# Turning the normalised tokens with transposing transfers from SyncE instead of TensorE and ScalarE

**Trace summary.** One profiled execution on the slowest core, in us unless ns is written; L12 is line 12 of the kernel. 1 busy time (PEld: TensorE's weight loads), 2 busy tenths in 40 slices (PEclk: granted clock), 3 DMA queues, 4 the chain that ended last, 5 costly groups with the idle time before them and its releaser, 6 DMA issues.

```text
span 3304.1 us, 43009 instructions; the slowest of 8 cores (3297.0 to 3304.1 us)
## 1 busy us (share of the span) xinstructions
PE 2975.4 (90%) x14086; PEld 1347.2 (41%) x14086; DVE 1966.0 (60%) x2783; ACT 1503.8 (46%) x1906; POOL 40.0 (1%) x55
## 2 busy tenths in 40 slices
PE   0000999999999999999999999999999999999999
PEld 0000444444444444444444444444444444444444
DVE  0456765657484765657484765657484765657481
ACT  0034645536272635536271635536271735536271
POOL 1002000000000000000000000000000000000000
PEclk9999999999999999999999999999999999999999
DMA  9494424334251424334251524334251524334241
GB/s 151 157 278 103 144 89 132 109 99 144 77 167 57 151 89 133 107 102 141 80 166 55 153 89 132 108 101 140 83 166 52 157 86 134 106 102 125 85 120 42
DMA packets 190705, 389.19 MB, mean 118 GB/s; under 512 B 20852, under 2 KB 21109, under 8 KB 190088
## 3 DMA queue, kind: packets, MB, share of 16 engines
q1 hardware_dynamic: 188216, 377.71, 36.7%
q0 software_dynamic: 2272, 8.72, 2.1%
HBM read 353.12 MB, written 48.23 MB: 121 GB/s over the span
## 4 chain that ended last, share of the span: by engine, by line
PE 90%; SPq 4%; DVE 2%; ACT 2%; DMA 1%; issue 0%; DVEq 0%; ACTq 0%
PE PA L275 27%; PE PA L292 27%; PE PA L239 7%; PE PV L325 7%; PE PV L239 7%; PE PK L239 7%; PE PA L308 3%; PE PA L282 3%; SPq L796 3%; ACT stg L658 2%; DVE pm L531 1%; SPq L813 1%; PE PK L231 1%; PE PA L301 1%; PE PA L248 1%; DMA xld<-xd 1%
## 5 line engine op out<-in xcount | busy, mean ns | idle before, releaser
L275 PE MATMUL PA<-xn_ct,ring 128*128 128x512 bf16 x4096 | 972.0, 379 | 0.0
L292 PE MATMUL PA<-wpj,h 128*128 128x512 bf16 x4096 | 904.9, 379 | 0.0
L275 PEld LDWEIGHTS PA<-xn_ct,ring 128*128 128x128 bf16 x4096 | 399.0, 97 | 489.4
L292 PEld LDWEIGHTS PA<-wpj,h 128*128 128x128 bf16 x4096 | 399.4, 98 | 476.4 <-issue 0.4
L511 DVE TENSOR_TENSOR gt<-gt,PV 128x512 f32<-128x512 f32 x128 | 88.0, 687 | 678.1 <-PE PV L325 373.8
L692 ACT ACTIVATE h<-PA,vec,scl 128x512 bf16<-128x512 f32 x512 | 378.0, 776 | 163.1 <-PE PA L282 160.1
L646 ACT ACTIVATE gt<-PA,scl 128x512 f32<-128x512 f32 x128 | 86.2, 686 | 753.9 <-PE PA L301 753.7
L456 DVE TENSOR_TENSOR_SCAN ext<-vw,ext,PK 128x512 f32<-128x512 f32 x128 | 163.9, 1281 | 225.5 <-PE PK L239 211.7
L239 PE MATMUL PA<-xr,ring 128*128 128x512 bf16 x1024 | 225.5, 381 | 25.3 <-DVE xr L428 25.3
L239 PE MATMUL PV<-xv,ring 128*128 128x512 bf16 x1024 | 241.9, 379 | 0.0
L239 PE MATMUL PK<-xk,ring 128*128 128x512 bf16 x1024 | 241.8, 379 | 0.0
(11 more groups left out here) (91 smaller groups left out, 2646.6 us busy)
## 6 DMA issues: line engine op xcount, KB each, us to landing
ring<-wfc_s SPq DMA_DIRECT2D x512, 256.0 KB, 2.6
xld<-xd SPq DMA_DIRECT2D x64, 512.0 KB, 5.7
ring<-wr_s SPq DMA_DIRECT2D x128, 256.0 KB, 2.9
xres<-xd SPq DMA_DIRECT2D x128, 256.0 KB, 2.6
ring<-wk_s SPq DMA_DIRECT2D x128, 256.0 KB, 2.5
ring<-wv_s SPq DMA_DIRECT2D x128, 256.0 KB, 2.5
y<-xres SPq DMA_DIRECT2D x128, 256.0 KB, 2.0
stg<-w_wfc SPq DMA_DIRECT2D x8, 2048.0 KB, 53.9
```

Of the source, the lines that this page charges most:

```text
L275: t = e.matmul(p, w[:, cb * 128:(cb + 1) * 128], xn_ct[:, o:o + 512], start=(cb == 0), stop=False)
L292: e.matmul(p, h[:, fb * 512 + tb * 128:fb * 512 + (tb + 1) * 128], wpj[:, o:o + 512], start=(fb == 0), stop=False)
```

**Timings so far.**

| what | value |
|---|---|
| time, median of 3 | 3311.37 us (3309.19 to 3711.0) |
| profiled execution | 3305.66 us, span of its slowest core 3304.1 us |
| PE busy | 2975.4 us, 90% of the span; 9 tenths or more in each slice but the first four |
| DVE / ACT busy | 1966.0 us (60%) / 1503.8 us (46%) |
| DMA | 389.19 MB, mean 118 GB/s |
| chain that ended last | PE 90%, SPq 4%, DVE 2%, ACT 2%, DMA 1% |
| granted TensorE clock | 0.996 to 1.000 on the 8 cores |
| from issue to landing | store `y<-xres` 2.0 us (256 KB), slab `ring<-wr_s` 2.9 us (256 KB) |
| one chunk | `middle` starts at 1075.73 us and again at 1261.23 us |

**Reference program.**

```python
xn = _layernorm(x, axis=-1)                       # x: (16, 4096, 1024)
# recurrent branch
xx = jnp.pad(xn, ((0, 0), (1, 0), (0, 0)))[:, :-1, :]
xk = xn * time_mix_k + xx * (1.0 - time_mix_k)    # xv, xr alike
k = jnp.einsum('btc,dc->btd', xk, Wk)             # v, r alike
rwkv = sigmoid(r) * wkv(time_decay, time_first, k, v)
s = jnp.einsum('btc,dc->btd', rwkv, Wo)
# feed-forward branch, 1024 -> 4096 -> 1024, weights rounded to 8 bits, rank 16 side path
h = gelu(qat_lora_linear(xn, W_fc, b_fc, A_fc, B_fc))
g = silu(qat_lora_linear(h, W_proj, b_proj, A_proj, B_proj))
x = x + s * g
```

**Change tried.** The 32 transposes of a chunk leave TensorE, and the 4 copies out of PSUM leave ScalarE. SyncE issues 32 transposing transfers a chunk instead, from `xnn` straight to `xn_ct`, all behind the next chunk's first 8 weight slabs and ahead of the current chunk's 8 stores. What waited for the copies (`middle`, the first `mix`) waits for all 32 transfers. In the first chunk they are issued ahead of the first slabs. The rows of `xn_ct` grow from 514 to 528 elements, so that each target begins on 32 bytes.

```diff
-XW = TC + 2
+XW = TC + 16
...
-                def turn(c, tb):
-
-                    e.wait_ge(v_xn, 4 * c + tb + 1)
-                    if tb >= 2:
-                        e.wait_ge(a_T, 4 * c + tb - 1)
-                    elif c > 0:
-                        e.wait_ge(v_e1, 8 * (c - 1) + 7 + tb)
-                    for cb in range(CB):
-                        t = e.transpose(bank_t(tb)[:, cb * 128:(cb + 1) * 128],
-                                        xnn[:, tb * 1024 + cb * 128:
-                                            tb * 1024 + (cb + 1) * 128], s_eyeb[:, :])
-                    t.then_inc(pe_T, 1)
...
                 def middle(i):
                     p = open_a(use_mid(i))
-                    e.wait_ge(a_T, 4 * (i + 1))
+                    e.wait_ge(q_T, 16 * 32 * (i + 1))
...
                 def key_value(i, db):
                     if db == 0:
                         e.wait_ge(v_mv, 8 * (i + 1))
-                    if db >= 2:
+                    if db >= 2 or i > 0:
                         e.wait_ge(v_e1, 8 * i + db - 1)
...
                     project(i, 0)
-                    if ahead:
-                        turn(i + 1, 0)
                     middle2(i)
-                    if ahead:
-                        turn(i + 1, 1)
                     project(i, 1)
                     project_end(i, 0)
                     project_end(i, 1)
                     output(i, 0)
-                    if ahead:
-                        turn(i + 1, 2)
                     output(i, 1)
-                    if ahead:
-                        turn(i + 1, 3)
...
                     if c > 0:
-                        e.wait_ge(pe_T, m - 3)
+                        e.wait_ge(q_T, 16 * 32 * c)
...
                     if cb == 0:
-                        e.wait_ge(a_T, 4 * (c + 1))
+                        e.wait_ge(q_T, 16 * 32 * (c + 1))
...
-                def turned(c, tb):
-                    e.wait_ge(pe_T, 4 * c + tb + 1)
-                    if tb == 0:
-                        if c > 0:
-                            e.wait_ge(pe_fc, FB * c)
-                        e.wait_ge(v_pv, c + 1)
-                    e.copy(xn3[:, :, 2 + tb * 128:2 + (tb + 1) * 128],
-                           bank_t(tb).rearrange("p (cb t) -> p cb t", t=128)
-                           ).then_inc(a_T, 1)
...
+                def turn(c):
+
+                    if c > 0:
+                        e.wait_ge(pe_fc, FB * c)
+                    e.wait_ge(v_pv, c + 1)
+                    for tb in range(4):
+                        e.wait_ge(v_xn, 4 * c + tb + 1)
+                        for cb in range(CB):
+                            o = tb * 1024 + cb * 128
+                            e.dma_start_transpose(
+                                out=xn_ct[:, cb * XW + 16 + tb * 128:
+                                          cb * XW + 16 + (tb + 1) * 128],
+                                in_=xnn[:, o:o + 128]).then_inc(q_T, 16)
...
                 e.wait_ge(v_qd, ALL_STAGED)
+                turn(0)
                 e.wait_ge(q_cr, 16 * 8)
                 for db in range(8):
                     fetch_slab(slab_r(0, db), wr_s, db)
...
                     if i + 1 < NCH:
                         for db in range(8):
                             fetch_slab(slab_r(i + 1, db), wr_s, db)
+                        turn(i + 1)
                     for g in range(8):
                         store(8 * i + g)
```

More of the change, by code:

```diff
@@ L150, in sem @@
             return ctx.enter_context(nc.semaphore("sem_" + name))
-        pe_small = sem("pe_small"); pe_T = sem("pe_T")
+        pe_small = sem("pe_small")
         pe_mid = sem("pe_mid"); pe_w = sem("pe_w"); pe_fc = sem("pe_fc")
         pe_mid2 = sem("pe_mid2"); pe_pj = sem("pe_pj"); pe_o = sem("pe_o")
-        a_A = sem("a_A"); a_T = sem("a_T"); a_ew = sem("a_ew"); a_q = sem("a_q")
+        a_A = sem("a_A"); a_ew = sem("a_ew"); a_q = sem("a_q")
         a_lv = sem("a_lv"); a_rs = sem("a_rs")
@@ L175, in build_nc @@
         q_small = sem("q_small"); q_a = sem("q_a"); q_bias = sem("q_bias")
-        q_B = sem("q_B"); q_wo = sem("q_wo")
+        q_B = sem("q_B"); q_wo = sem("q_wo"); q_T = sem("q_T")
         q_ck = sem("q_ck"); q_cv = sem("q_cv"); q_cr = sem("q_cr"); q_fs = sem("q_fs")
@@ L244, in middle @@
                     p = open_a(use_mid(i))
-                    e.wait_ge(a_T, 4 * (i + 1))
+                    e.wait_ge(q_T, 16 * 32 * (i + 1))
                     for cb in range(CB):
-                        o = cb * XW + 2
+                        o = cb * XW + 16
                         t = e.matmul(p[0:16, :], afc[:, cb * 16:(cb + 1) * 16],
@@ L329, in _ @@
                 e.wait_ge(q_small, 16 * N_SMALL)
-                for tb in range(2):
-                    turn(0, tb)
                 for m in range(2):
@@ L339, in _ @@
                              start=True, stop=True).then_inc(pe_small, 1)
-                for tb in range(2, 4):
-                    turn(0, tb)
                 e.wait_ge(q_a, 32)
@@ L350, in _ @@
                             expand(i, fb)
-                    ahead = i + 1 < NCH
                     project(i, 0)
-                    if ahead:
-                        turn(i + 1, 0)
                     middle2(i)
-                    if ahead:
-                        turn(i + 1, 1)
                     project(i, 1)
@@ L407, in previous @@
                     if c % 8 == 0:
-                        e.memset(xn3[:, :, 1:2], 0.0).then_inc(v_pv, 1)
+                        e.memset(xn3[:, :, 15:16], 0.0).then_inc(v_pv, 1)
                     else:
                         e.wait_ge(v_mv, 8 * c)
-                        e.tensor_copy(xn3[:, :, 1:2], xn3[:, :, 513:514]
+                        e.tensor_copy(xn3[:, :, 15:16], xn3[:, :, 527:528]
                                       ).then_inc(v_pv, 1)
@@ L416, in mix @@
                     o = cb * XW
-                    now, ago = xn_ct[:, o + 2:o + 514], xn_ct[:, o + 1:o + 513]
+                    now, ago = xn_ct[:, o + 16:o + 528], xn_ct[:, o + 15:o + 527]
                     d = num if cb % 2 == 0 else den
                     if cb == 0:
-                        e.wait_ge(a_T, 4 * (c + 1))
+                        e.wait_ge(q_T, 16 * 32 * (c + 1))
                         e.wait_ge(v_pv, c + 1)
@@ L660, in _ @@
                                      ).then_inc(a_q, 1)
-                e.wait_ge(v_qd, ALL_STAGED)
-                for tb in range(4):
-                    turned(0, tb)
                 e.wait_ge(g_ms, 5)
@@ L696, in _ @@
                     inverse(i, 7)
-                    if ahead:
-                        turned(i + 1, 0)
                     e.wait_ge(pe_mid2, i + 1)
@@ L701, in _ @@
                                  func=AF.Copy, scale=scl[0:16, 5:6]).then_inc(a_A, 1)
-                    if ahead:
-                        turned(i + 1, 1)
                     gate(i, 0)
                     gate(i, 1)
-                    if ahead:
-                        turned(i + 1, 2)
-                        turned(i + 1, 3)
                     for g in range(2, 8):
```

**Outcome.** The edit cost 0.54% of the run time.

The changed kernel takes 3329.07 us against 3311.3 us: a ratio of 1.0054 with a 95% interval of 1.0037 to 1.0072, so 18 us slower (12 to 24 us). The profiled execution took 3326.57 us, the span of core 0 in it is 3324.6 us. Some executions of most kernels here took longer, with a lower granted clock on the cores of one die or both (3618 to 3901 us for the changed kernel, 0.84 to 0.91 on such a die), and every ratio leaves them out.

What follows compares the result with a forecast made beforehand. TensorE was taken to bound the kernel behind the first stage. To 3311 us came 90 us for 15 later chunks and 40 us at the start, about 3440 us, range 3280 to 3680 us.

Steps and rivals of the forecast that it cites:

- What the transposes cost TensorE: On TensorE's path in each chunk: removing the 32 transposes saves about 2 us a chunk, 32 us in all.
- The price of one transposing transfer: On SyncE's queue: estimated 1.3 us each, nearly three plain issues of 0.46 us, so a run takes 44 us.
- The start: In the first chunk nothing hides the run: the first product moves by 44 us less the old turn's 4, 40 us.
- The deadline in a chunk: Two mixes and the third final precede the fourth output: up to 36 us free, stall 8, net 6, 90 in all.
- the stores and fetches behind the run: On the queue after the transfers in a chunk, with a ring of three: about the same deadline, 36 us.
- a us of run beyond the deadline: In a later chunk: each us of the run past about 36 us stalls TensorE by a us.

**Why the prediction had the direction right and the size wrong.**

I forecast 3440 us, 129 us more; it came to 3329 us, 18 us more. The main cause of the measured slowdown is the first chunk: 32 transposing transfers run for 42.2 us between the end of the weights' rounding and the first mix, when TensorE has nothing else to do, and the first product moved by 41.6 us on core 0 (330.5 to 372.2 us). With the first chunk alone turned by TensorE and ScalarE again, the kernel takes 0.9944 of the time before instead of 1.0054, 36 us less. The 15 later chunks gave back 17.9 us on core 0 (2798.1 to 2780.2 us). The two terms, 41.6 less 17.9, are the 23.6 us by which its span grew (3301.0 to 3324.6 us); in the profiled executions the slowest core of each kernel differs by 20.5 us (3304.1 to 3324.6), and in the timed ones by 18 us.

**What the transposes cost TensorE: right.** I put it at 2 us a chunk. With the mixes moved one final later, which removed the stall, core 0 needs 2767.3 us for 15 chunks instead of 2798.1 us, which is 2.05 us a chunk.

**The price of one transposing transfer: right.** I estimated 1.3 us, nearly three plain issues, with no row of the kernel before to measure it by. SyncE's queue deals with one in 1.23 us in the median on the even cores, 1.20 us on the odd ones, and a run of 32 takes 41.2 us, 1.29 us for each, and lands 44 us after the last expand, as forecast. The table in the section "The three transpose paths" of the page "VectorE: DVE Perf Modes" of the Trainium skill gives 1309 ns for a 128x128 bf16 transpose through the DMA crossbar, and 390 ns for one on TensorE. On the first the trace agrees for the time on the queue: 1232 ns is 6% below that figure, 1202 ns 8%. From its issue to its landing a transfer takes 2.3 us. For TensorE the trace shows 219 ns for one, and eight in a row cost 0.45 us of the path, 56 ns each, and the path is what counts; there the measurement decides.

**The start: right.** I said that nothing hides the first run, so that the first product moves by 40 us. It moved by 41.6 us on core 0, and turning the first chunk the old way took 36 us off the time, or 40 us with the mixes one final later in both kernels.

**The deadline in a chunk: wrong, and nearly the whole miss.** Each of the 8 pieces of a chunk is an `output` on TensorE and then a `final` on VectorE, which reads its PSUM bank; the next chunk's mixes wait for the last transfer, and the first two of them stand on VectorE between the second final and the third. I said that two mixes and the third final must be done before the fourth output, which put the deadline 36 us after the last expand and left a stall of 8 us, a net loss of 6 us in each of 15 chunks, 90 us. In fact `output` for piece `g` (0 to 7) of chunk `i` waits for `v_sg >= 8 * i + g - 1`. That semaphore counts finals whose first operation is done, and stands at 8 * i + g + 1 after that of piece g; so it asks for the final two pieces back, the last that used the same PSUM bank. The fourth output (g = 3) needs the second final, which stands ahead of the mixes; the third final is wanted by the fifth output, one project and one output later, 8.85 us. With the 2 us of transposes gone from the path the deadline is 36 + 9 - 2, near 43 us, and the run ends at 44 us, over it by about 1 us on the even cores and hardly at all on the odd ones. With this one step mended the forecast's terms give a gain of 1 us a chunk instead of a loss of 6, and 3311 + 40 - 15 = 3336 us. A second slip was hidden behind it: the four groups of transposes all stood between the last expand and the output that I thought would wait, so the 2 us that they took bring that output forward and lengthen its wait, and by my own deadline the net loss was 8 us and not 6.

The trace shows where the deadline is: in the chunk whose transfers start at 1215.66 us on core 0 the fourth output doesn't wait and the fifth waits 1.12 us for the third final, and such waits come to 10.8 us in the whole kernel. When the mixes were moved one final later, with the transfers as they were, that wait went and the time fell to 1.0025 of the kernel before. I had given the stores and fetches behind the run about the same deadline; they stood where they had stood in that kernel, and no wait was left, so they weren't what held TensorE. With 40 transfers in a later run instead of 32, so 10.3 us longer, TensorE waited 10.05 us more in a chunk. So a us of run beyond the deadline makes TensorE wait for about a us, as I had said, and it was the place of the deadline that was wrong. (That kernel's time grew by more than the waits, by some 30 us; the granted clock behind each wait, below, is the likely reason.)

The change does pay once its run is off the start and the third final out from behind the mixes: with the first chunk turned by TensorE and ScalarE, and the mixes one final later, the kernel took 0.9904 of the time before (0.9882 to 0.9925).

**What to carry to other kernels.**

When work moves to a queue that runs beside the bottleneck, its price is how far its end lies beyond the deadline, so find the deadline exactly: write down which call each semaphore's count stands for, and count the buffers between producer and consumer. One step of such a count moved the deadline by 8.85 us in each of 15 chunks here. Then look at the ends of the program apart: a serial run of 42 us that a steady chunk hides stands in the open before the first product, and there TensorE, which bounds the kernel later but waits idle at that point, is the better choice.

**What the runs showed of the hardware.**

- A transposing transfer of 128x128 bf16 (32 KB) holds SyncE's queue for 1.23 us, a plain one of 256 KB for 0.46 to 0.48 us in a row of eight. While a run lasts (1220 to 1255 us) the DMA engines are busy for 0.13 of the time, and TensorE isn't slowed: the clock is 1.00, and 32 products of 512 columns take 7.07 us as before.
- The price differs by core: 1232 ns in the median on each of the four even cores, 1202 ns on each of the odd ones, in all five kernels with such transfers. Over 32 of them it is 0.9 us, enough to decide which cores end last. Why it differs stays open.
- A stall of 11.23 us, seen with 40 transfers in a later run instead of 32, costs more than itself: the granted clock of TensorE stood at 0.50 after it, 1.2 of 2.4 GHz, and the eight products that followed took 3.57 us instead of 1.89 us; with the 15 stalls the span grew by 30 us more than the waits, and the products of `output` were busy for 24.5 us longer. Around a stall of 1.12 us (1257 to 1267 us in the changed kernel) it stayed at 1.00. The Trainium skill, page "TensorE: Matmul & The Clock Gate", section "What's actually happening", says that the throttled state is the default and activity releases it. The trace agrees: in the slice of the trace with these eight products the clock stood at 0.50, in the next one, full of products, at 0.84, and then at 1.00.
